# Sliding attention: inverse sums by logarithm and exponential on ScalarE, lengths of k with 128 moving columns

**Profiler page.** One profiled execution on the slowest core, in us unless ns is written; L12 is line 12 of the kernel. 1 busy time (PEld: TensorE's weight loads), 2 busy tenths in 40 slices (PEclk: granted clock), 3 DMA queues, 4 the chain that ended last, 5 costly groups with the idle time before them and its releaser, 6 DMA issues.

```text
span 3233.1 us, 41018 instructions
## 1 busy us (share of the span) xinstructions
PE 2661.0 (82%) x15734; PEld 1723.3 (53%) x15734; DVE 2186.1 (68%) x4115; ACT 1378.1 (43%) x2436; POOL 572.6 (18%) x482
## 2 busy tenths in 40 slices
PE   5789897886788678989788878869878989778888
PEld 1256674453485323766454448659845455444554
DVE  6987888998999899988699876651174243552331
ACT  5533336563552453333365555441134335334342
POOL 2700001115690054000011108200010100000000
PEclk8999997787887689989788779869989999789899
DMA  3000001110000000000211110007400000000000
GB/s 146 0 1 1 1 1 34 33 37 8 1 1 1 0 1 0 1 33 1 69 34 33 27 59 1 1 1 227 132 1 2 0 2 1 7 1 1 1 2 7
DMA packets 51924, 73.18 MB, mean 23 GB/s; under 512 B 5776, under 2 KB 41360, under 8 KB 51088
## 3 DMA queue, kind: packets, MB, share of 16 engines
q1 hardware_dynamic: 51728, 70.56, 7.2%
HBM read 52.32 MB, written 1.44 MB: 17 GB/s over the span
## 4 chain that ended last, share of the span: by engine, by line
PE 39%; DVE 16%; issue 5%; ACT 3%; POOL 1%; DMA 0%; SPq 0%; DVEq 0%; POOLq 0%; ACTq 0%
PE ps L108 35%; PE ps L111 3%; DVE wide_q L138 3%; DVE conv L135 2%; DVE state L141 2%; DVE inverse L147 1%; DVE qk L129 1%; POOL long L129 1%; DVE stream_a L132 1%; DVE outT L144 1%; DVE stats L153 1%; DVE x L129 1%; DVE turned L129 0%; DMA turned<-conv 0%; ACT L120 0%
## 5 line engine op out<-in xcount | busy, mean ns | idle before, releaser
L108 PEld LDWEIGHTS ps<-held_ffn,hidden 128*128 128x128 f32 x2304 | 298.4, 191 | 160.1 <-issue 108.6
L121 ACT ACTIVATE grown<-ps,bias_grown 128x512 f32<-128x512 f32 x288 | 198.0, 688 | 324.9 <-PE ps L108 318.1
L108 PE MATMUL ps<-held_ffn,hidden 128*128 128x128 f32 x2304 | 306.6, 276 | 22.1 <-DVE hidden L135 22.1
L129 POOL TENSOR_TENSOR qk<-conv,held_const 128x512 f32<-128x512 f32 x64 | 93.0, 1455 | 1030.2 <-DVE conv L135 1030.2
L135 DVE SCALAR_TENSOR_TENSOR conv<-conv_in,held_l1a,conv 128x512 f32<-128x512 f32 x288 | 207.5, 738 | 29.4 <-ACT conv L121 26.0
L129 POOL TENSOR_TENSOR long<-long,product 128x512 f32<-128x512 f32 x136 | 199.3, 1502 | 155.5 <-ACT product L121 154.9
L135 DVE SCALAR_TENSOR_TENSOR hidden<-ps,bias_kept,grown 128x512 f32<-128x512 f32 x288 | 210.7, 745 | 3.3
L132 DVE TENSOR_SCALAR grown<-grown,bias_fallen 128x512 f32<-128x512 f32 x288 | 139.2, 484 | 83.7 <-ACT grown L121 82.8
L138 DVE TENSOR_REDUCE wide_q<-ps 128x4 f32<-128x512 f32 (+1 forms) x128 | 114.4, 954 | 95.6 <-PE ps L108 95.6
L129 POOL TENSOR_TENSOR part<-state,c_rows 128x512 f32<-128x512 f32 x128 | 162.4, 1297 | 85.8 <-issue 48.5
L159 POOL MEMSET wide_q<- 128x1536 f32 x8 | 11.0, 1378 | 925.5 <-ACT rstd L121 925.5
(11 more groups left out here) (440 smaller groups left out, 5820.2 us busy)
## 6 DMA issues: line engine op xcount, KB each, us to landing
ring<-lags SPq DMA_DIRECT2D x64, 512.0 KB, 4.5
turned<-conv SPq DMA_DIRECT2D x256, 64.0 KB, 2.0
held_ffn<-in_ffn SPq DMA_DIRECT2D x1, 4690.0 KB, 18.7
held_l1a<-in_l1a SPq DMA_DIRECT2D x2, 2120.0 KB, 15.7
held_l3f<-in_l3f SPq DMA_DIRECT2D x1, 2824.0 KB, 12.2
held_rows<-in_rows SPq DMA_DIRECT2D x1, 1044.5 KB, 8.0
out<-x SPq DMA_DIRECT2D x4, 256.0 KB, 2.6
held_const<-in_const SPq DMA_DIRECT2D x1, 785.0 KB, 4.9
```

The lines of the kernel that those rows point to most:

```text
L108: return self.sent(self.real.matmul(out, lhsT, rhs, **kw), cost, 0.15)
L121: return self.sent(self.real.activation(out, a, func, **kw), cost)
L129: return self.vector(self.real.tensor_tensor(out, a, b, op), columns(out))
```

**Timings so far.**

| what | value |
|---|---|
| time, median of 3 runs (range) | 3241.55 us (3233.91 to 3244.31) |
| profiled execution: time / span | 3234.41 us / 3233.1 us |
| TensorE busy | 2661.0 us (82%) |
| VectorE busy | 2186.1 us (68%) |
| ScalarE busy | 1378.1 us (43%) |
| GpSimd busy | 572.6 us (18%) |
| mean granted TensorE clock (share of full speed) | 0.882 |
| chain that ended last, by engine | PE 39%, DVE 16%, issue 5%, ACT 3%, POOL 1% |

**Reference program.**

```python
q, k, v = (dwconv(x @ W.T + b) for W, b in ((Wq, bq), (Wk, bk), (Wv, bv)))   # 4 taps, causal
q, k = rotary(q, k)
q, k = (a / sqrt(sum(a * a, -1) + 1e-12) for a in (q, k))
scores = q @ k.T * D_HEAD ** -0.5         # only keys 0 to 63 tokens back count
out = softmax(scores) @ v @ Wo.T + bo
```

**Patch.** The reciprocal of the sums leaves VectorE's list. ScalarE gets a logarithm (from PSUM) and an exponential with scale -1 in its place, at a set place in its own list: the inverse of the first unit of a group behind the next group's second projection copy, that of the second unit behind the roots of the next group. The lengths of k are computed with all 128 columns of the block matrix as moving data (so every head's sum is repeated 64 times) in place of 2 columns of it, and ScalarE reads every 64th column of the result.

```diff
         def lengths_k(g):
...
             for t in range(NT):
-                mm = pe.matmul(st.ps(1)[:, 2 * t:2 * t + 2], tile(b.square[:, 1, :], t), w.heads64[:, 0:P:D],
-                               start=True, stop=True)
+                mm = pe.matmul(st.tiles(1)[:, t, :], tile(b.square[:, 1, :], t), w.heads64, start=True, stop=True)
...
-            k_inv = b.k_inv[:, g % 2, :, :].rearrange("p t j -> p (t j)")
-            act.activation(k_inv, st.ps(1)[:, 0:2 * NT], ACT.Ln, bias=w.tiny[:, 0:1]).then_inc(s.k_log)
+            k_inv = b.k_inv[:, g % 2, :, :]
+            act.activation(k_inv, st.tiles(1)[:, :, 0:P:D], ACT.Ln, bias=w.tiny[:, 0:1]).then_inc(s.k_log)
...
+        def invert(u):
+
+            yield act.wait_ge(s.mixed, u + 1)
+            if u >= 2:
+                yield act.wait_ge(s.normed, u - 1)
+            act.activation(b.inverse[:, u % 2, :], st.ps(3)[:, 0:T], ACT.Ln).then_inc(s.sum_log)
+            yield act.wait_ge(s.sum_log, u + 1)
+            act.activation(b.inverse[:, u % 2, :], b.inverse[:, u % 2, :], ACT.Exp, scale=-1.0).then_inc(s.inverse)
...
             if more:
                 yield from copy(3 * g + 3)
                 yield from copy(3 * g + 4)
+            yield from invert(2 * g)
+            if more:
                 yield from square(g + 1, 0)
             yield from exps(2 * g + 1)
             if more:
                 yield from copy(3 * g + 5)
                 yield from square(g + 1, 1)
                 yield from roots(g + 1)
+            yield from invert(2 * g + 1)
+            if more:
                 yield from keep_v(g + 1)
...
         def norm(u):
             g, q = part(u)
             yield ve.wait_ge(s.mixed, u + 1)
-            if u >= 2:
-                yield ve.wait_ge(s.normed, u - 1)
-            ve.reciprocal(b.inverse[:, u % 2, :], st.ps(3)[:, 0:T]).then_inc(s.inverse)
             yield ve.wait_ge(s.inverse, u + 1)
```

More of the change, by code:

```diff
@@ L852, in windowed_attention @@
     L = Layer(m, NORM + "cleared projected copied begun convolved squared fill_q fill_k fill_v root_log root "
-              "k_log k_root v_copied cosed sined rotated scaled scores exps mixed inverse normed out kept "
+              "k_log k_root v_copied cosed sined rotated scaled scores exps mixed sum_log inverse normed out kept "
               "back biased summed")
```

**Forecast.** It took VectorE as the tighter engine in the sliding attention, then TensorE, whose idle share caps the gain near 75 us. Half of that, 38 us, off 3241.55 us gave 3203 us, range 3168 to 3240.

**Effect.** New time over old: 0.9955, so close to no change.

| kernel | median (range), runs | ratio to before, 95% interval |
|---|---|---|
| before | 3238.28 us (3233.91 to 3245.40), 7 | |
| after | 3223.74 us (3213.89 to 3234.81), 7 | 0.9955 [0.9937, 0.9972] |

The change gains 14.5 us, 0.45%. The profiled execution after is the longest of its seven: 3234.81 us, span 3233.5 us, beside a span of 3233.1 us before. So the two traces are equally long, and what they can show is where time moved between stages. They can't show the 14.5 us as such.

The account below looks back on a forecast made before the run.

Parts of the forecast that it names:

- a term put at nothing: Layers outside the two sliding-attention stretches: the prediction gave them no change in time, neither gain nor loss.
- 38 us for the attention: In the two stretches where both streams run sliding attention, about 540 us in all: a gain of 38 us.
- TensorE's idle share of about 14%: In the sliding attention: TensorE's idle time caps the gain near 75 us at the clock of 0.82 to 0.84.
- the half: In the sliding attention: half of the 75 us cap, as handovers stay and ScalarE's queue gets fuller.
- VectorE was the tighter engine: In the sliding attention: VectorE busy 71 to 74 of 80 us, TensorE 67 to 70; the change removes 112 us from VectorE.
- The pair on ScalarE: In the sliding attention: logarithm and exponential take 0.9 us per pair, 58 us over 64 pairs.
- TensorE was foreseen to become the limit: In the sliding attention: with VectorE down to about 57 of 80 us, TensorE sets the limit.
- the wider matmuls for the lengths of k cost little: In the sliding attention: 128 streamed columns in place of 2 add at most some 10 us on TensorE.
- A better clock: On TensorE, with the wider matmuls for the lengths of k: perhaps a better clock, no size given.
- The strongest way to end slower: ScalarE's in-order queue: an inverse waiting for its mix delays the other stream, 0.4 us per unit over 64, about 3267 us.

**Why the prediction was right in direction and wrong in size.**

- **Main cause, a term put at nothing.** The forecast of 3203 us was the time before less 38 us for the attention: the sum put every layer outside the attention at nothing, without a reason. That step failed. The change alters the durations that the scheduler assumes, and with them the fixed list of every engine for the layers behind, the delta rules first. With the full change and, outside the attention, the order of the kernel before (the old list) it took 3167.63 us, 69.7 us less than before; with the old attention and the changed kernel's order elsewhere (the new list) 3281.22 us, 43.9 us more. So a gain of some 70 us was made, and the new list took 56 us of it (3223.74 less 3167.63 us): 44 us as with the old attention, and by the traces another 12 us or so in the second attention. That leaves the measured 14.5 us.
- **How the list costs.** Under the old list the two streams enter the second delta rule 6.8 us apart (by the first statistics of its norm on VectorE), and both recurrences, a chain of 8 short steps for each stream, run side by side. Under the new one it is 21.3 us, and the long matmuls of one stream's gate, which comes behind its recurrence, stand between the other's short steps on TensorE. One step waited 9.85 us in that way, and the recurrence of both streams stretched from 20.8 to 73.2 us. The Trainium skill's page PSUM — Partial Sum Buffer, section Engine vs sequencer instructions, says that matmuls start and complete in program order; by that rule a later, shorter matmul can't pass, and the trace agrees: the 0.79 us of work came behind all ten long matmuls. The granted clock has a part as well. In the 11 us around that wait it was 0.50, the lower of its two levels, behind 25 us in which TensorE was busy for 19.7 us at a mean of 0.73; the ten matmuls of 512 columns took about 0.94 us each, where the shortest of that width in the attention took 592 ns. The distance is itself made by the list: it is 21.5 us with the new list and the old attention, and 6.9 us with the old list and the new attention. How much of the cost is the distance, the exact interleaving or the clock under the new list wasn't separated. In the first delta rule, which lost 13.1 us, the steps stretched from 16.8 to 25.5 us; the rest of that loss wasn't followed.
- **The gain in the attention was mis-sized, and its way was another.** The prediction took TensorE's idle share of about 14% as what there was to win, a cap of about 75 us at a fixed clock of 0.82 to 0.84, and took half, 38 us, for handovers and ScalarE's fuller queue. No row stood behind the half. The two stretches in which both streams run the attention gave 59.0 us with the change and 72.6 us with the old list elsewhere (547.5 less 474.9). But TensorE's idle time wasn't filled: over both stretches it was 105.3 us before and 101.3 us after. What fell is its busy time, from 442.2 to 387.3 us for nearly the same matmuls, as the clock rose from 0.80 and 0.79 to 0.94 and 0.92. Whether the faster pace raised the clock or the clock set the pace wasn't separated.
- **Right: VectorE was the tighter engine.** With the inverse sums moved alone the kernel took 3221.21 us, as fast as with both parts, 3223.74 us. With the lengths of k changed alone TensorE's busy time fell by 28.6 us at a higher clock, but the two stretches only by 8.0 us, with VectorE's work unchanged. The pair on ScalarE takes 791 ns (900 were estimated), and ScalarE is busy 61 to 63 of 80 us (58 were foreseen). TensorE was foreseen to become the limit, and alone it didn't: in the first stretch of 235.3 us it is busy for 190.0 us, VectorE for 187.6 and ScalarE for 173.2.
- **Right: the wider matmuls for the lengths of k cost little.** They keep TensorE busy for 19.3 us in the first stretch of the changed kernel, against 17.0 us for the narrow ones with the inverse sums moved alone; some 10 us for both stretches were allowed. A better clock was called possible: with the k lengths changed alone it rose from 0.80 to 0.88 in the first stretch and the kernel gained 9.8 us. On top of the moved inverse sums this part brought nothing that can be measured in the kernel's time.
- **The strongest way to end slower** was a queue on ScalarE that holds up the other stream. VectorE did wait 24.0 us for inverses in the first stretch, but the stretch still got 33.9 us shorter.
- **Luck.** That the measured 3223.74 us still lies in the range of 3168 to 3240 us, in the direction that was forecast, is in part luck: the attention gained more than the 38 us, the layers behind it lost what hadn't been counted, and the two errors have opposite signs.

**What to carry to other kernels.**

Where a scheduler interleaves several streams by assumed durations, a change to one stage is also a change to the list of every stage behind it; cut the traces at the same events and compare the stages that the diff doesn't touch. Replaying the old order outside the changed part separates the two effects in one run, and here it brought another 56 us (3223.74 less 3167.63). Look first at chains of short steps: here the loss could be seen where the other stream's long matmuls stood between them.

**What the runs showed of the hardware that wasn't expected.**

Four matmuls with 2 moving columns in each group of heads, replaced by four with 128 and with every engine's order unchanged, raised TensorE's mean granted clock: over the whole kernel it was 0.887 to 0.895 in ten runs, against 0.877 to 0.885 in fourteen runs of the kernel before. In the traces the means over the two attention stretches are 0.88 and 0.85 in place of 0.80 and 0.79. How large the rise is there isn't sure from single executions, as the old attention with only the list elsewhere exchanged had 0.85 and 0.83. The mean mixes the two levels of 1.2 and 2.4 GHz: 0.80 means that the lower one was granted for 40% of the stretch (1 less half of 0.40).

Relieving VectorE raised the clock as well, to 0.96 in the first stretch with the narrow matmuls still there. TensorE's idle time hardly changed by it (49.4 and 47.6 us), but as many matmuls came in 232.5 us as in 269.2 us before.

A reciprocal of 256 columns from PSUM took VectorE 1753 ns, where its product over the same 256 columns took 421 ns. The Trainium skill's page VectorE: DVE Perf Modes, section First, the fixed hardware budget, says that the reciprocal is an iterative divide with a repeat count of 8; the trace agrees in so far as the reciprocal is longer, by a factor of 4.2 between the two whole instructions; it doesn't show the single repeats.
